# A pipelined perceiver layer on one core, without the five constant products of a pass

### What does this kernel compute?

```python
x = x + xattn(layernorm(x), ctx, ctx, ...)   # cross attention, sparsemax over 256 keys
x = x + attn(layernorm(x), ...)              # window attention (7), keys and values through W_lat
x = x + ffn(layernorm(x), ...)               # router, 8 experts, top 2, exact gelu

def sparsemax(x):                            # tau by sorting and cumulated sums
    ...
    return jnp.clip(x - tau, 0.0)
```

### What was edited?

The five constant products of a pass are no longer issued; all other steps keep their order.

```diff
 ORDER = {
     "PE": """
-        F:scores2+ F:warm_scores3+ F:scores3+ F:stats C:logits+ B:warm_turn2 C:turn2 F:v0+ C:attend2 B:flag B:again0 F:v1+
+        F:scores2+ F:scores3+ F:stats C:logits+ C:turn2 F:v0+ C:attend2 B:flag B:again0 F:v1+
         B:tau B:weights0 F:norm B:again1 B:weights1 F:queries B:attend C:proj B:out F:keys B:norm2 C:router B:qkv F:scores0
-        F:scores1 B:latent B:warm_windows B:windows""",
+        F:scores1 B:latent B:windows""",
...
-WARM = {"warm_scores3": ("s7", 1), "warm_turn2": ("fl", 3), "warm_windows": ("l0", 1)}
...
-        def pe_warm(pe, step, t):
-
-            name, times_over = WARM[step]
-            wait_free(pe, name, t)
-            for _ in range(times_over):
-                mm(ps(name)[:, :], ident[:, :], flat(wk[:, :, :]), start=True, stop=True)
-
         def pe_step(pe, stage, step, t):
-            if step in WARM:
-                return pe_warm(pe, step, t)
```

### Where does the old version spend its time?

The page is one execution under the profiler, slowest core; times in us unless marked ns, Lnnn a source line. Parts: engine busy times, 40 slices in busy tenths (PEclk is TensorE's granted clock), DMA queues, the critical chain, the costliest instruction groups (busy, mean ns, idle before and its releaser), DMA issues.

```text
span 577.9 us, 13846 instructions
## 1 busy us (share of the span) xinstructions
PE 478.8 (83%) x4726; PEld 379.7 (66%) x4726; DVE 351.9 (61%) x1449; ACT 345.0 (60%) x1097; POOL 174.4 (30%) x285
## 2 busy tenths in 40 slices
PE   5547788789689789879987965879989996999995
PEld 2424565676476467557656644658879996999994
DVE  2587878678868958876876898974246431111111
ACT  2288698879788968977978896764234310111110
POOL 4402611602602432160260252623123531222222
PEclk9965999889889889998988968779999998999998
DMA  8200260010010010019940000230489542693221
GB/s 292 65 1 1 104 245 1 13 45 1 2 49 10 1 49 11 1 43 296 283 118 1 11 1 2 86 96 10 158 279 323 145 103 39 183 298 67 38 38 20
DMA packets 38217, 50.99 MB, mean 88 GB/s; under 512 B 3937, under 2 KB 31841, under 8 KB 38145
## 3 DMA queue, kind: packets, MB, share of 16 engines
q1 hardware_dynamic: 20560, 21.38, 13.2%
q10 hardware_dynamic: 12800, 19.60, 10.1%
q0 software_dynamic: 4784, 9.12, 6.8%
HBM read 34.35 MB, written 15.74 MB: 87 GB/s over the span
## 4 chain that ended last, share of the span: by engine, by line
PE 47%; ACT 18%; DVE 15%; POOL 11%; issue 5%; DMA 1%; ACTq 1%; POOLq 0%; DVEq 0%; SPq 0%
ACT junk L712 13%; PE bank L1233 8%; PE bank L1243 7%; PE bank L1384 5%; PE bank L535 5%; PE bank L1395 4%; PE bank L554 4%; POOL guess L967 4%; DVE st_scores L843 3%; ACT scores L647 3%; PE bank L486 2%; PE bank L505 2%; DVE junk L858 2%; POOL a L1003 2%; PE bank L520 2%
## 5 line engine op out<-in xcount | busy, mean ns | idle before, releaser
L712 ACT ACTIVATE junk<-scores,u_it 128x256 bf16<-128x256 f32 x415 | 204.8, 499 | 31.2 <-DVE u_it L898 16.6
L858 DVE SCALAR_TENSOR_TENSOR junk<-scores,u_it,blank 128x256 bf16<-128x256 f32 x225 | 98.4, 492 | 0.0
L712 ACT ACTIVATION_READ_ACCUMULATOR junk<-scores,u_it 128x1 f32 x415 | 79.7, 192 | 0.0
L1249 ACT ACTIVATE scores<-bank 128x512 f32<-128x512 f32 x24 | 14.3, 597 | 79.4 <-PE bank L1233 79.4
L843 DVE BATCH_NORM_STATS2 st_scores<-scores 128x6 f32<-128x256 f32 x128 | 43.3, 411 | 11.3 <-ACT scores L647 11.3
L1017 PE MATMUL bank<-wk,ident 128*128 128x512 f32 x62 | 36.8, 714 | 9.6 <-ACT scores L647 9.6
L998 POOL TENSOR_TENSOR e<-a,mx 128x1024 f32<-128x1024 f32 x8 | 15.2, 1900 | 92.1 <-DVE mx L815 92.1
L1285 POOL DMA_INDIRECT out<-xn,token x12 | 18.6, 1551 | 75.8 <-DVE xn L1278 75.8
L404 POOL TENSOR_SCALAR ve<-mv 128x1 f32<-128x1 f32 x24 | 4.9, 202 | 119.4 <-DVE mv L398 118.8
L535 PE MATMUL bank<-aT,vz 128*32 128x64 f32 x1024 | 36.1, 225 | 3.1 <-DVE aT L783 2.7
L535 PEld LDWEIGHTS bank<-aT,vz 128*32 128x32 f32 x1024 | 35.0, 111 | 4.8 <-issue 4.7
(11 more groups left out here) (193 smaller groups left out, 1046.8 us busy)
## 6 DMA issues: line engine op xcount, KB each, us to landing
lists<-blank SPq DMA_DIRECT2D x1, 9540.0 KB, 39.3
ctxT<-in_ctxT SPq DMA_DIRECT2D x8, 512.0 KB, 4.4
wup<-in_upT ACTq DMA_DIRECT2D x4, 1024.0 KB, 5.5
wdn<-in_downT ACTq DMA_DIRECT2D x4, 1024.0 KB, 9.2
wup<-in_upT POOLq DMA_DIRECT2D x2, 1024.0 KB, 9.1
wdn<-in_downT POOLq DMA_DIRECT2D x2, 1024.0 KB, 12.6
scores<-in_upT ACTq DMA_DIRECT2D x2, 1024.0 KB, 6.1
scores<-in_downT ACTq DMA_DIRECT2D x2, 1024.0 KB, 9.0
```

The costliest lines, as they stand in the source:

```text
L712: last = act.activation(junk[:, b, j, :], s_sb[i][:, b, j, :], ACT.Relu, bias=u_it[:, it, b, j:j + 1], accum_out=f_it[:, it, b, j:j + 1])
L858: last = dve.scalar_tensor_tensor(out=junk[:, b, j, :], in0=s_sb[i][:, b, j, :], scalar=u_it[:, it, b, j:j + 1], in1=zeros, op0=ALU.add, o ...
```

### How fast was the old version?

| | |
|---|---|
| median of three runs | 580.53 us |
| profiled execution, its own time | 579.67 us |
| its span | 577.9 us |
| mean granted TensorE clock | 0.917 |
| PE busy | 478.8 us (83%) |
| DVE busy | 351.9 us (61%) |
| ACT busy | 345.0 us (60%) |
| POOL busy | 174.4 us (30%) |
| constant products (line 1017) | 62 instructions, 36.8 us, the first at 18.0 us, the last at 330.5 us |

### What was predicted before the run?

Bound: no single engine but a 47.85 us loop of PE, ACT, DVE and POOL handing over. 580.5 - 3.9 (`windows` wait) - 1.5 (pipeline filling) + 1.5 (low clock) = 576.6 us, 8 times in 10 between 571.5 and 584.5 us.

### Faster or slower?

Slower: a run takes 0.81% more time than it did.

The kernel without the five products took 584.65 us (584.0 to 585.53, four runs) against 580.33 us: a ratio of 1.0081, 95% interval 1.0054 to 1.0108. It is 4.3 us slower, and the profiled executions differ by as much: spans of 582.2 and 577.9 us.

The account below looks back on a forecast made before the run.

Parts of the forecast that it names:

- penalty for the clock: In `v0` after `turn2`: a low clock taking part of it costs some passes tenths beyond the slack; 1.5 us added.
- ways to the other side: Clock stays 0.50 through `turn2`, `v0`, or falls behind: six passes lose 2 us each, about 587 us; slower: 0.24.
- The wait ahead of `windows`: Product ahead of `windows` holds PE 1.13 us; DVE's wait should go, saving 0.65 us a pass, 3.9 us in all.
- The filling of the pipeline: Product inside the scores counts only while the pipeline fills; removing it saves 1 to 2 us, 1.5 in the sum.
- The low clock at `turn2`: With three products ahead gone, PE idles about 9 us and `turn2` runs at clock 0.50, 3.36 against 1.91 us.

### Why was the prediction wrong?

**Main cause.** The change made the kernel slower mainly because it shortened TensorE's instruction stream by 125 instructions (13846 against 13721 instructions of all engines in the two traces), and not mainly because it took matmuls away: with these gone and the code's length kept, the time is 0.2% (at most 0.41%) longer. Since then a fetch of instructions comes due while 2 MB of expert weights fill the DMA engines, and TensorE stands still for 2.54 us (1.65 us in a second trace of the same kernel) after 112 of 128 small matmuls, at about 414 us. This run of 128 matmuls thus lost 2.9 us of the 4.3 us in all. Four runs show it. Semaphore increments in place of the products, so that the code keeps its length: no gap, 579.6 us, 0.2% over the kernel before. All products kept, but the code shifted by 130 increments: 583.5 us, 0.8% over, with a gap. A whole block of 256 increments added to the changed kernel: gap and time (584.8 us) stay. The changed kernel with the weights' load issued 8 us earlier: no gap, 581.6 us against 584.6 us.

**Why just there.** 128 matmuls with 128 weight loads are 256 instructions, one fetch of 16,384 bytes, and they run in 4.4 us; the weights' load keeps the DMA engines full for about 6 us. Elsewhere in the end phase of this trace 8 to 31 us pass from one fetch to the next, and no gap stands at one. The kernel before had a fetch under the same load, also between 414 and 415 us, and no gap. Its stream is 125 instructions longer up to here, so it is cut at other places, and this code must have been needed later; that is argued from the count, not measured.

The Trainium skill, Runtime: NRT & Kernel Launch, section "Instruction fetch mechanics", says that an engine's instruction memory is a FIFO refilled in blocks of 16 KiB, 256 instructions, through a DMA queue of the sequencer's own, and that this cost is mostly hidden. The traces agree on the blocks (36 packets of 16,384 bytes on the instruction queue q8 after, 37 before, and 37 again with 256 instructions added to the changed kernel), and on the cost with one exception, the 2.54 us shown here.

**The step that failed: the sum had no term for TensorE's own code.** It took 580.5 us, gave credit for waits that should go, added a penalty for the clock, and arrived at 576.6 us. That the end phase, untouched by the diff, could change was not among its ways to the other side; the way that it gave was the clock, and with the mean clock just as low (0.888) but the code's length kept the kernel took 579.6 us. By the ratios, 1.0081 for the change and 1.0022 with the code's length kept, this term is 0.6%, 3.4 us, of which 2.9 us in the first trace are followed to the gap.

**The wait ahead of `windows`, 3.9 us expected, 0 came.** The prediction held that the product in front kept TensorE from starting, since VectorE waits for `windows` 5.1 us in six passes. The wait is 5.1 us after, too:

```profile
DVE a L809 <- PE bank L576: 5.1, 6, 0.9
```

TensorE's own wait tells why:

```profile
237.02 1.12 PE L576 MATMUL bank<-klT,q 32*128 32x64 f32 x32 [1.06 <-DVE vz L801]
```

`windows` writes four banks, and the last of them, bank 6, holds the latent values until VectorE has read them. The product had filled exactly that wait (1.13 us of matmul for 1.06 us of waiting). It stood on the path in time, but was not what held `windows` back; the prediction did not ask what else `windows` waits for.

**The filling of the pipeline, 1.5 us expected, none kept.** Without the product in the scores the changed kernel did come to the product of the flag earlier (62.17 against 63.59 us). But the products behind it then ran at a granted clock of 0.50, the 1.2 GHz level, and took 2.09 and 3.26 us instead of 1.17 and 2.00 us; the first query-key-value products started 0.9 us later than before. With semaphore increments in place of the products the transposes at the end of this stretch came 0.6 us earlier than before (68.09 against 68.66 us; 69.60 us in the changed kernel); why is open. From there to the last pass the changed kernel gained 1.6 us, 2.3 us less than the 3.9 us credited for the waits alone.

**The low clock at `turn2`: forecast rightly.** It took 3.3 to 3.6 us in all five passes that have it; before it had been about 3.4 us in three and 1.91 us, at a clock of 1.00, in two. As forecast, it hardly touched the path: the changed kernel entered the last pass 0.6 us early in both of its traces. The 1.5 us added for a low clock in `v0` can't be told apart in them. A later stretch even gained: the second group of score products for the attention weights, 2.1 us in five passes before, took 1.17 us in two of these five, and in all five in the second trace. `turn2` in one pass after, with the idle time that now lies ahead of it:

```profile
248.72 3.30 PE L588 MATMUL bank<-ident,a 128*64 128x128 f32 x16 [9.07 <-POOL a L1001]
```

**What the missing matmuls may have cost.** With the code's length kept the kernel without products is still 0.2% (0.03 to 0.41%) over the one with them. The traces point to one place, the hand-over to the end phase: a group of 24 query-key-value products at 380 us took 4.20 us before and 4.27 us with the products kept and the code shifted, at a granted clock of 0.68 and 0.67. In five of the six traces without the products, that with increments in their place among them, it took 4.95 to 5.05 us, at 0.56 to 0.57; in the sixth, with the weights' load moved later, it took 4.29 us. So it goes with the missing products in most executions, but is not shown to come from them.

**What stays open.** The gap does not account for the whole of each difference. All products kept and the code shifted cost 4.7 us, while the run of 128 matmuls lost 1.8 us; moving the load saved 3.1 us, and 1.4 us of it lie at the 128 matmuls. The trace with increments in place of the products was 2.1 us ahead of the changed kernel's before the gap. Whether other fetches, the clock or chance take the rest, no run isolates; the first block of the experts' loop, for instance, took 5.46 us before, 6.17 us after, 6.06 us with all products kept and 5.68 us with the load moved. The fetch is late in its start and not in its packet (1.1 us of 2.4 to 2.6 us until TensorE went on); what holds the start back under the load no trace shows.

### What carries over to other kernels?

An instruction that does nothing useful still holds a place in the engine's code, so taking it out moves every later fetch; before a small change is judged, replace the removed instructions by as many idle ones, and see whether the time follows the work or the length; then compare the timelines, since not all that comes back need be the fetch. In a timeline, a gap that is put down to "issue", within instructions of one group that wait for nothing, is to be compared with the instruction queue's and the loads' packets at that time (the label alone proves nothing: it also stood before products that waited for their weights); what helped here was to move the bulk load away from the stretch of short instructions, 8 us earlier, which saved 3 us; 7 us later it landed too late for its own use, and the kernel took 587.6 us. And a filler in front of a step costs only what the step's own waits leave: look at everything that the step waits for, here four banks and not the first alone.

### What did the runs show of the hardware?

- An instruction fetch can come late under an ordinary load: beside one at about 370 GB/s it began so late that TensorE stood still for 1.4 to 2.5 us in four traces, always after 112 or 113 of the same 128 matmuls; with the load moved away there was no gap, in two traces.
- 128 matmuls of 128x64 and their weight loads, 256 instructions, ran in 4.43 us.
- The mean granted clock told nothing of the time: 0.917 went with 577.9 us, 0.888 with 577.1 us, 0.889 with 582.2 us of span (the second on another chip, where the kernel before had spans of 574.8 to 578.6 us).
